# V stored as two planes, one of high and one of low halves, and the convolution's banks emptied by two instructions

### Which function is being tuned?

```python
qk = einsum('oc,bchw->bohw', w_qk, xw)             # xw: batch-normalised windows
v  = einsum('oc,bchw->bohw', w_v, xw)
attn  = softmax(einsum('bnqd,bnkd->bnqk', q, k) / 8)
x_spa = einsum('bnqk,bnkd->bnqd', attn, vh)
xc = x_spa*attn_w + dw3(v)*c3_w + dw5(v)*c5_w + dw7(v)*c7_w + v   # depthwise, SAME, inside a window
out = x + einsum('oc,bchw->bohw', w_proj, windows_back(xc))
```

### What was edited?

V's high halves of all windows come first and the low halves behind them; inside a plane a channel of a group has four halves, 8 bytes. The convolution's result, 4 bytes for each element, lies over both planes: windows 0 and 1 of each group over the high plane, 2 and 3 over the low one. A bank is therefore emptied by two instructions of 98 x 256 elements where one of 98 x 512 did it before, on ScalarE (even banks) and on VectorE (odd banks).

```diff
-        vq = vc[:].bitcast(F16).rearrange("p (x c u y) -> p u x c y", x=NW // YW, u=2, y=YW)
-        conv = vc[0:T2].rearrange("p (x c y) -> p x c y", x=NW // YW, y=YW)
+        vq = vc[:].bitcast(F16).rearrange("p (u x c y) -> p u x c y", u=2, x=NW // YW, y=YW)
+        conv = vc[0:T2].rearrange("p (h x c y) -> p h x c y", h=2, x=NW // YW, y=YW // 2)
...
-        def conv_part(s, b):
+        def conv_parts(s, b):
             cps = slice((2 * s + b) * CB, (2 * s + b + 1) * CB)
-            return conv[:, :, cps], ps[0:T2, CONVB[s] + b].rearrange("p (n x y) -> p x n y", n=CB, y=YW)
+            src = ps[0:T2, CONVB[s] + b].rearrange("p (n x h y) -> p h x n y", n=CB, h=2, y=YW // 2)
+            return [(conv[:, h, :, cps], src[:, h]) for h in range(2)]
...
                     m = nc.tensor.transpose(ps[:, CTB[r % 2] + j // WB, j % WB * T2:(j % WB + 1) * T2],
-                                            conv[:, x, :, y], ident[0:T2, 0:T2])
+                                            conv[:, y // 2, x, :, y % 2], ident[0:T2, 0:T2])
...
-                nc.scalar.mul(*conv_part(s, 0), 1.0 / (UP * UP_OUT)).then_inc(conv_read, 1)
+                for dst, src in conv_parts(s, 0):
+                    m = nc.scalar.mul(dst, src, 1.0 / (UP * UP_OUT))
+                m.then_inc(conv_read, 1)
...
-                dst, src = conv_part(s, 1)
-                nc.vector.tensor_scalar(dst, src, 1.0 / (UP * UP_OUT), None, ALU.mult).then_inc(conv_read_b, 1)
+                for dst, src in conv_parts(s, 1):
+                    m = nc.vector.tensor_scalar(dst, src, 1.0 / (UP * UP_OUT), None, ALU.mult)
+                m.then_inc(conv_read_b, 1)
```

### What did one profiled run look like?

How to read it: one execution, slowest core, us unless ns; L and a number is a source line. 1 busy time by engine, 2 the same in 40 slices (tenths; PEclk the granted TensorE clock), 3 DMA queues, 4 the chain that set the end, 5 groups by cost and what they waited for, 6 DMA issues and landing times.

```text
span 617.3 us, 21190 instructions; the slowest of 8 cores (607.1 to 617.3 us)
## 1 busy us (share of the span) xinstructions
PE 560.3 (91%) x9557; PEld 447.6 (73%) x9557; DVE 404.3 (65%) x731; ACT 343.8 (56%) x593; POOL 209.3 (34%) x195
## 2 busy tenths in 40 slices
PE   0799998988999999999999999999999989998895
PEld 0567776767976877867975787787975777777873
DVE  8876666663597756654698666564488665664396
ACT  2768887883343666654543666564442665653331
POOL 8323333331243344333144334333055333421031
PEclk9999999978999999989999999999899998999798
DMA  6332662222003656322001665242000752222006
GB/s 178 90 96 55 158 158 56 54 53 55 3 1 89 225 162 173 92 55 54 3 1 46 209 218 161 60 100 56 3 2 5 206 159 54 54 63 73 2 1 208
DMA packets 44041, 53.88 MB, mean 87 GB/s; under 512 B 5680, under 2 KB 37424, under 8 KB 43952
## 3 DMA queue, kind: packets, MB, share of 16 engines
q1 hardware_dynamic: 43952, 52.53, 31.2%
HBM read 13.99 MB, written 12.85 MB: 43 GB/s over the span
## 4 chain that ended last, share of the span: by engine, by line
PE 62%; DVE 18%; DMA 7%; ACT 5%; SPq 4%; issue 2%; DVEq 0%
PE ps L481 19%; PE ps L555 14%; PE ps L499 9%; DMA PT<-pt 7%; PE ps L579 6%; DVE xb L962 5%; PE ps L517 4%; PE ps L620 4%; PE ps L540 3%; DVE O L947 3%; SPq L332 2%; PE ps L598 2%; DVE taps L971 2%; SPq L341 2%; ACT k L724 1%
## 5 line engine op out<-in xcount | busy, mean ns | idle before, releaser
L481 PE MATMUL ps<-xn,wqk 128*128 128x392 f16 x768 | 147.3, 342 | 0.6 <-DVE k L871 0.3
L413 POOL TENSOR_TENSOR Pn<-Pn,rs 128x392 f32<-128x392 f32 x64 | 55.3, 867 | 251.1 <-DVE rs L923 251.1
L481 PEld LDWEIGHTS ps<-xn,wqk 128*128 128x128 f16 x768 | 71.4, 98 | 57.1 <-issue 8.0
L555 PE MATMUL ps<-PT,vc 128*64 128x98 f16 x1536 | 98.9, 285 | 11.0 <-DMA PT<-pt 8.2
L555 PEld LDWEIGHTS ps<-PT,vc 128*64 128x64 f16 x1536 | 95.1, 216 | 15.3 <-DMA PT<-pt 10.0
L499 PE MATMUL ps<-wv,xn 128*64 128x128 f16 x3072 | 98.0, 220 | 1.8 <-issue 1.8
L499 PEld LDWEIGHTS ps<-wv,xn 128*64 128x64 f16 x3072 | 88.0, 110 | 14.3 <-issue 13.3
L421 POOL TENSOR_TENSOR xc<-O,xc 128x392 f16<-128x392 f32 x47 | 43.3, 935 | 132.7 <-ACT xc L767 132.7
L713 ACT ACTIVATE xf<-xb,bna 128x392 f32<-128x392 f32 x64 | 69.9, 1101 | 9.0 <-DVE bna L867 8.8
L620 PE MATMUL ps<-xc,wp 128*128 128x392 f16 x384 | 68.9, 329 | 6.2 <-DVE xb L962 5.7
L733 ACT ACTIVATE vc<-ps 128x512 f16<-128x512 f32 x64 | 38.3, 598 | 53.8 <-PE ps L499 45.4
(11 more groups left out here) (73 smaller groups left out, 714.1 us busy)
## 6 DMA issues: line engine op xcount, KB each, us to landing
kd<-k SPq DMA_DIRECT2D x64, 196.0 KB, 3.4
PT<-pt SPq DMA_DIRECT2D x64, 196.0 KB, 3.7
xb<-in_x SPq DMA_DIRECT2D x24, 392.0 KB, 5.9
out_x<-xb SPq DMA_DIRECT2D x24, 392.0 KB, 4.6
out_x<-xb SPq DMA_DIRECT2D x2, 980.0 KB, 5.8
xb<-in_x SPq DMA_DIRECT2D x2, 784.0 KB, 8.2
xb<-in_x SPq DMA_DIRECT2D x2, 588.0 KB, 7.8
out_x<-xb SPq DMA_DIRECT2D x2, 588.0 KB, 4.4
```

Source lines behind the costliest of these rows:

```text
L413: nc.gpsimd.tensor_tensor(Pw[:, b], Pw[:, b], rs[:, b].unsqueeze(2).broadcast_to([P, N2, T]), ALU.mult).then_inc(p_ready, 1)
L481: m = nc.tensor.matmul(tokens(ps[:, QKB + g % 2, 0:ROW]), wqk[:, u, kc, h * P:(h + 1) * P], xn[:, v, r % 2, kc, :, 0:T], start=(n == 0 and ...
L555: m = nc.tensor.matmul(tokens(to), v_head(u, r * N2 + j, ob), PT[:, v, :, j // 2, ob, j % 2], start=(n == 0), stop=(n == NP - 1))
```

### How long did it take before?

| | |
|---|---|
| time, median of 3 runs | 617.42 us (616.93 to 619.87) |
| the profiled execution's own time | 619.22 us |
| span of its slowest core | 617.3 us |
| TensorE matmul / weight load busy | 560.3 us (91%) / 447.6 us (73%) |
| VectorE / ScalarE / GpSimd busy | 404.3 / 343.8 / 209.3 us |
| chain that ended last | TensorE 62%, VectorE 18%, DMA 7%, ScalarE 5% |
| L555 (attend) in that chain | 14% |
| transposes of P, L540, 128 columns of float32 | 33.6 us busy, 256 |
| emptying a convolution bank, ScalarE L758 | 18.5 us busy, 32, 601 ns each |

### What was predicted before the run?

TensorE was taken to bound the kernel, busy for 91% of the span and carrying 62% of the last-ending chain. Terms summed as 617.4 - 41 + 1 = 577; predicted 578 us, range 567 to 598 us.

### Faster or slower?

The kernel now needs 5.5% less time.

The changed kernel takes 582.9 us (median of 4 runs, 582.24 to 583.57) against 617.17 us, a ratio of 0.9446 (95% interval 0.9424 to 0.9468): 34.3 us less. The profiled execution of the changed kernel has spans of 575.0 to 580.9 us on its cores.

The account below looks back on a forecast made before the run.

Parts of the forecast that it names:

- The main cause: Attend's weight loads of V: half the step doubles the rate, a load some 31 ns, an attend 1.5 to 1.6 us.
- The second emptying instruction: At each emptied convolution bank: a second fixed cost of 0.17 us, only an image's last showing, under 1 us in all.
- Rows of images 1 to 3: Transposes of P wait for GpSimd; their second half comes 0.9 to 1.0 us sooner, not 1.5; 21 rows, 20 us.
- The step that failed: Image 0's seven rows, with V's projection ahead of P's transposes too: each keeps about 1.4 us, 10 us.
- The transposes of the convolution: Same 16-byte weight step: from 137 to about 100 ns each saves 9 us, 5 counted as VectorE's additions follow closely.
- the attends inside the convolutions: The attend standing inside each image's convolution keeps 1.5 us, four times, 6 us.
- The two failed terms: Image 0's seven rows, forecast 10 us, and the convolution's transposes, counted at 5 us.

### Why was the prediction right, and where it was not?

**The main cause, shown.** V's channels lie 8 bytes apart for attend's weight loads, where they lay 16 bytes apart. The load path needed 95.1 us for 1536 loads of 64 columns and now needs 50.2 (62 and 33 ns a load), attend 98.9 and now 53.7 us; the kernel went from 617.17 to 582.9 us. With only the step put back to 16 bytes and the two planes kept, attend took 98.8 us and the kernel 617.85 us, ratio 0.9984 to the kernel before. At a step of 4 bytes the load fell to 24 ns (37.0 us) and attend to 40.8 us, the pace of the scores, whose weight has no gaps. The forecast of a load, 31 ns, and of an attend, 1.5 to 1.6 us, met 33 ns and 1.67 us.

In the float16 loads a line of 16 bytes costs about 1 ns: 64 columns lie in 64 lines before (62 ns) and in 32 after (33 ns); in the third case, 16 lines, the matmul is the slower one. The Trainium skill, "SBUF — State Buffer", section "Door 1: The DMA port swizzle", says that SBUF has 16-byte cachelines and that each access that crosses to a new line pays a penalty. For these loads the trace agrees. The same section of the Trainium skill has a stride of 8 bf16 elements as free, and two hits in a line as enough for full rate; there the measurements decide otherwise, as float16 columns 16 bytes apart cost 62 ns and 8 bytes apart 33 ns where 4 bytes apart cost at most 24. Nor does the number of lines account for the float32 loads further down, which cost the same at 16 and at 8 bytes.

**The second emptying instruction costs nothing that shows.** Forecast was a fixed cost of 0.17 us at each bank and under 1 us in all. With only this part of the change made, the kernel took 617.38 us, ratio 0.9996 (0.9972 to 1.0019). The two instructions overlap and take 0.06 to 0.08 us more than the single one (0.76 against 0.69 us on VectorE), so the term per bank was more than twice too large, and TensorE's waits for the emptied banks stayed at 0.9 and 0.8 us in all.

**Rows of images 1 to 3: right in size.** It was forecast that each keeps 0.9 to 1.0 us of 1.5, because P's second half is ready only 4.5 us after the scores, 20 us in 21 rows. An undisturbed row went from 12.15 us to 11.28, 0.87 us of attend's 1.42. That P sets it now is shown twice. With V's channels only 4 bytes apart attend is 0.43 us shorter still, and rows take 11.28 us again. And with V's first bank put ahead of the transposes of P in both kernels, so that it fills the wait, a row goes from 12.08 us to 10.68: 1.40 us, the whole of attend's saving. The changed kernel takes 572.4 us in that order.

The 21 rows gave more than 21 times 0.87, which is 18.3 us. These three images gave 28.6 us between the attends in their convolutions, 24.3 without those attends themselves (three times 1.42). The other 6 us came from stops and from the clock, and were not forecast: ahead of these attends TensorE waited 6.1 us for the DMA of P before and 3.3 after, and the same 480 matmuls of the projections took 91.5 and 88.7 us (granted clock of image 1's rows 0.98 before, 1.00 after). What shortened the stops was not tested.

**The step that failed: that image 0 keeps about 1.4 us in each of its seven rows, 10 us.** Up to the attend in its convolution image 0 gave 4.2 us, and five of the seven steps from attend to attend gave 0.1 us or nothing. The rest is 0.5 us ahead of the first attend, 1.3 us in the one row that had been longer (15.92 us, with a stop of 1.5 us inside V's matmuls, and 14.61 after), and 2.2 us in the step to the attend in the convolution. One of the rows that gave nothing, before and after, cut from projection to projection (busy time of TensorE's matmuls, its weight loads, VectorE, ScalarE and GpSimd, then granted clock, DMA share, GB/s):

```profile
95.99:110.65 14.66, 13.56 (x257) 10.80 (x256) 9.71 (x18) 12.73 (x21) 3.61 (x4) 1.00 0.20 50
```

```profile
94.05:108.68 14.63, 12.15 (x257) 9.39 (x256) 9.69 (x18) 12.70 (x21) 4.79 (x5) 1.00 0.24 58
```

TensorE is busy 1.4 us less in a row of the same length: 14.66 and 14.63 us. ScalarE is busy 12.7 of them. It copies the convolution's taps out of PSUM in these rows, 3.29 us in one piece ahead of the exponentials and of the reading of O, for which the transposes of P then wait. The changed kernel:

```profile
99.36 3.29 ACT L777 CAST taps<-ps 49x512 f16<-49x512 f32 x4 [0.40 <-PE ps L469]
...
106.46 1.07 ACT L751 ACTIVATE O<-ps,aw 128x392 f32<-128x392 f32 x2
...
107.58 1.10 PE L542 MATMUL ps<-ident,Pn 128*128 128x128 f32 x8 [1.78 <-ACT O L751]
```

In image 0 these waits are 7.0 us in 6 after the change and were 1.1 us in 3 before. I had looked at TensorE's order in these rows and not at ScalarE's load. With a part of these copies given to VectorE the waits fell to 2.4 us in 3, and the six steps from 14.1 to 14.7 us to 12.6, 13.5, 14.4, 14.1, 13.5 and 12.1 us, which shows that ScalarE's work held them; the kernel took 580.4 us (ratio 0.9402, 0.9342 to 0.9461, not apart from the changed kernel's), because the first attend came 4.3 us later: VectorE's copy held up the scores of row 1.

**The transposes of the convolution: forecast 5 us, measured none.** It was assumed that their weight loads speed up with the step like attend's, from 137 to about 100 ns each. They are float32, and took 35.0 us at 16 bytes and 34.9 at 8; only without a gap, 4 bytes apart, did they fall to 28.3 us (111 ns). So the loads did hold them, but the step of 8 bytes is worth nothing to float32. The stretch was as long after the change as before, with VectorE busy for 22.1 of 23.8 us:

```profile
167.48:191.26 23.78, 22.23 (x161) 14.97 (x162) 22.13 (x38) 8.54 (x16) 11.05 (x13) 1.00 0.01 1
```

```profile
162.40:186.30 23.90, 22.29 (x164) 15.00 (x163) 22.21 (x39) 8.52 (x16) 11.13 (x13) 1.00 0.00 1
```

VectorE does not take all that faster transposes give: with the 4-byte step the whole stretch, from the first of these transposes to the next image's projections, took 27.8 us instead of 29.1 in each of images 0 to 2, 1.2 us of the 1.65 us or so (6.6 over four images) by which the transposes were shorter. So the failing part of this term is the assumed speed of the load, and not the overlap.

**The sum.** Forecast 20 + 10 + 6 + 5 - 1 = 40 us; the two profiled spans differ by 36.4: 24.3 in the rows of images 1 to 3, 4.2 in image 0, 4.3 in the attends inside the convolutions of images 0 to 2, and 3.6 behind the start of the attend in the last convolution. Of that last term 1.5 us is attend; the rest is mostly clock, not the change: the 240 matmuls of the last convolution that follow took 10.0 us from 574.5 us on the slowest core of before, at a granted clock of 0.74, and 7.7 us from 540.3 us on that of after, at 1.00. The predicted 578 us was 4.9 us too low. The two failed terms were 11 us too large together; that the total came so near is partly luck, as the rows gave some 4 us more than forecast, by stops and clock that the forecast did not have.

### What carries over to other kernels?

Where a matmul with a gap in its weight is slower than one of the same shape without, price the load by its step from the rows of both; here 16 to 8 bytes halved it for float16 and did nothing for float32. Before counting a shortened stage for every row it stands in, ask in each kind of row what else has to be ready, and which engine has least idle time: the same 1.4 us were worth 0.9 in the rows of three images and nothing in most rows of the fourth. Where two totals do not settle which wait holds a row, compare one undisturbed row of each kernel. And a layout has several readers: the step that was best for the weight (4 bytes) cost the convolution, where V is the moving operand, 39 us, more than the whole gain of 34.

### What did the runs show of the hardware beyond the forecast?

- A moving operand of 64 float16 columns in 16 runs of 8 bytes, or 8 runs of 16 bytes, took 33 to 35 ns a matmul (50.4 and 53.3 us for 1536); in 32 runs of 4 bytes it took 58 ns (89.7 us).
- A float32 weight of 128 columns took 132 ns on the load path at steps of 16 and of 8 bytes (33.8 and 33.7 us for 256) and 101 ns at 4 bytes (25.9 us). The float16 weight gained at both steps. Why they differ stays open.
- Writing V without gaps instead of in runs of 8 bytes with gaps changed nothing on VectorE (667 ns for 512 elements both times) or ScalarE (598 and 599 ns).
